# Order of the first splits and copies, and the width of the warm-up matmuls, in a gated scan with a binary FFN

## The edit

Three edits. On ScalarE the first half of hT_hi is copied ahead of W_in's second split. On VectorE the first two tiles of rows are scaled ahead of W_in's first low part. The warm-up matmuls have 128 columns in place of 64, and their number stays 10.

```diff
@@ ScalarE
             split_in(0)
             halve_bdt()
+            x_high_first(0)
             split_in(1)
-            x_high_first(0)
             x_high_first(1)
             split_dt()
             silu("u", 0, 0)
@@ TensorE
             def busy(n):
                 for i in range(n):
-                    nc.tensor.matmul(wide[0][:, 0:P // 2], ones[:], ones[:, 0:P // 2], start=True, stop=True)
+                    nc.tensor.matmul(wide[0][:, 0:P], ones[:], ones[:], start=True, stop=True)
@@ VectorE
             mean_squares(0, 0, 2)
             mean_squares(0, 2, 4)
+            scale_rows(0, 0, 2)
             split_in_low(0)
-            scale_rows(0, 0, 2)
             scale_rows(0, 2, 4)
             split_in_low(1)
             mean_squares(1)
```

## The program it belongs to

```python
h = x * rsqrt(mean(x * x, -1) + 1e-5) * w_norm          # x: 8 x 256 x 128, float32
uv = einsum('bkd,ed->bke', h, W_in)                     # W_in: 512 x 128
u, z = silu(uv[..., :256]), uv[..., 256:]
lam = sigmoid(einsum('bki,ji->bkj', u, W_dt) + b_dt)
s_t = lam_t * s_{t-1} + (1 - lam_t) * u_t               # scan over the 256 positions
x = layernorm(x + (x + einsum('bki,di->bkd', s * silu(z), W_out)))
# binary FFN: bw = mean(|w|, axis 1) * sign(w)
x = layernorm(x + (x + gelu(x @ bw1.T + b1) @ bw2.T + b2))
```

## Baseline

| | before |
|---|---|
| time, median of 3 (range) | 71.31 us (70.84 to 71.55) |
| profiled execution: time, span | 71.43 us, 69.3 us |
| TensorE matmul busy | 63.1 us, 91% |
| VectorE busy | 57.4 us, 83% |
| ScalarE busy | 51.7 us, 75% |
| GpSimd busy | 23.1 us, 33% |
| W_in's first low part on VectorE (L845) | at 4.86 us, 0.48 us |
| W_in's second split on ScalarE (L373) | at 5.30 us, 0.51 us |
| W_in's second low part on VectorE (L845) | at 6.34 us, 0.48 us |
| first projection (L632) | at 7.04 us |
| first silu (L406) | at 10.69 us |

### Its profile

One profiled execution on the slowest core, in us unless ns is written; L12 is line 12 of the kernel. 1 busy time (PEld: TensorE's weight loads), 2 busy tenths in 40 slices (PEclk: granted clock), 3 DMA queues, 4 the chain that ended last, 5 costly groups with the idle time before them and its releaser, 6 DMA issues. The chain is left out here.

```text
span 69.3 us, 1292 instructions
## 1 busy us (share of the span) xinstructions
PE 63.1 (91%) x360; PEld 51.8 (75%) x360; DVE 57.4 (83%) x170; ACT 51.7 (75%) x98; POOL 23.1 (33%) x44
## 2 busy tenths in 40 slices
PE   4998999999999999999789999999998999999600
PEld 4994998574888977879464489799985869999500
DVE  0078995699999999999997999999999797646960
ACT  5135508999999983984999989999759999593400
POOL 5044408310000000089029100019771601766740
PEclk9999999999999999999999999999999999999996
DMA  0799998000000000000000000000000005006243
GB/s 0 199 242 304 314 343 225 2 0 0 5 9 0 0 0 0 0 5 0 0 0 0 0 0 0 9 0 0 0 0 0 5 0 151 9 0 168 59 129 98
DMA packets 7190, 3.95 MB, mean 57 GB/s; under 512 B 912, under 2 KB 6928, under 8 KB 7184
## 3 DMA queue, kind: packets, MB, share of 16 engines
q1 hardware_dynamic: 6896, 3.87, 19.3%
q10 hardware_dynamic: 288, 0.00, 0.2%
HBM read 2.82 MB, written 1.05 MB: 56 GB/s over the span
## 5 line engine op out<-in xcount | busy, mean ns | idle before, releaser
L315 POOL TENSOR_TENSOR rstd<-mv,minus_half 128x4 f32<-128x4 f32 x4 | 6.4, 1604 | 26.1 <-DVE mv L932 26.1
L406 ACT ACTIVATE hid<-wide,b_sb,alpha 128x512 f32<-128x512 f32 x16 | 11.3, 791 | 0.8 <-PE wide L697 0.8
L712 PE MATMUL rows<-bw2T,hid 128*128 128x128 f32 x96 | 11.4, 276 | 0.0
L712 PEld LDWEIGHTS rows<-bw2T,hid 128*128 128x128 f32 x96 | 11.1, 192 | 0.4 <-issue 0.4
L908 DVE TENSOR_TENSOR_SCAN s<-lam,s 128x512 f32<-128x512 f32 x8 | 9.7, 1214 | 0.0
L320 POOL TENSOR_TENSOR rstd<-mv,minus_half 128x2 f32<-128x2 f32 (+2 forms) x7 | 5.8, 827 | 7.8 <-DVE mv L983 7.8
L679 PEld LDWEIGHTS rows<-wout_sb,z 128*128 128x128 f32 x64 | 7.6, 192 | 0.5 <-issue 0.2
L679 PE MATMUL rows<-wout_sb,z 128*128 128x128 f32 x64 | 7.8, 275 | 0.0
L664 PE MATMUL wide<-u,wdt_sb 128*128 128x512 f32 x16 | 7.4, 592 | 0.0
L695 PE MATMUL wide<-x1T_hi,sign 128*128 128x512 f32 x16 | 7.2, 449 | 0.0
L839 DVE CUSTOM_DVE_ANT_0 square<-x_sb 128x128 f32<-128x128 f32 x16 | 3.7, 287 | 3.9 <-DMA x_sb<-in_x 3.9
(11 more groups left out here) (94 smaller groups left out, 141.7 us busy)
## 6 DMA issues: line engine op xcount, KB each, us to landing
x_sb<-in_x SPq DMA_DIRECT2D x3, 256.0 KB, 4.4
w_sb<-in_w SPq DMA_DIRECT2D x2, 256.0 KB, 5.4
out_y<-v SPq DMA_DIRECT2D x2, 256.0 KB, 2.5
out_y<-v SPq DMA_DIRECT2D x3, 128.0 KB, 1.8
x_sb<-in_x SPq DMA_DIRECT2D x2, 128.0 KB, 2.7
win_sb<-in_W_inT SPq DMA_DIRECT2D x2, 128.0 KB, 2.8
wdt_sb<-in_W_dtT SPq DMA_DIRECT2D x1, 256.0 KB, 4.1
w1T_sb<-in_w1T SPq DMA_DIRECT2D x1, 256.0 KB, 4.9
```

Of the source, the lines that this page charges most:

```text
L315: nc.gpsimd.tensor_tensor(rstd1[:, g], mv1[:, g, :, 1], minus_half[:], ALU.pow).then_inc(rstd1_ready, 1)
L406: nc.scalar.activation(dst, wide[i % BANKS][:], func, **more).then_inc(chunk_taken, 1)
L712: last = nc.tensor.matmul(dst[:, j - a], hid[:, g % 2, c, j * P:(j + 1) * P], bw2T[:, c], start=(c == 0 and not residual), stop=(c == HC - 1))
```

## On the chip

Faster: a run takes 1.1% less time than it did.

The changed kernel takes 70.48 us (median of 4, 70.34 to 70.61), against 71.28 us before. The ratio is 0.9893, with a 95% interval of 0.9845 to 0.9942. The profiled execution took 70.48 us with a span of 68.5 us, against a span of 69.3 us before.

The account below looks back on a forecast made before the run. The prediction took the chain from the first rows' scale through transposes and hT_hi to TensorE's first projections, beside a nearly gapless VectorE, as the bound: 71.3 - 0.7 = 70.6 us, range 69.8 to 71.6.

Parts of the forecast that it names:

- a clock that stays low: TensorE without an earlier clock: gain of 0.2 us or nothing; with transposes held back and group 1 delayed, 71.9 us.
- The denser warm-up would bring 2.4 GHz ahead of the first projections: TensorE's head: if 2.4 GHz comes before 7 us, the first projections, 0.41 us each until about 10.3 us, save over 1 us.
- Doubling the columns would cost at most 0.5 us: TensorE's warm-up: 64 columns took 0.215 us each, 128 take 0.24 us at the low level, at most 0.5 us more altogether.
- Scaling the first rows first would bring xs 0.3 us forward: VectorE's head: xs started at 5.25 us behind W_in's low part, with factors ready at 4.92 us; scaled first, done about 0.3 us earlier.
- the reason given: First projection on TensorE: it follows the first xs, done about 0.3 us earlier, and the first hT_hi.
- would delay VectorE by 0.7 us: Split moved behind the hT_hi copy: free for ScalarE, but VectorE's second low part and groups 1 to 3 come roughly 0.7 us later.
- About 0.7 us of gain would be left at hT_lo of group 1: VectorE idled 1.45 us before hT_lo of group 1 at 12.78 us; with its work 0.7 us later, about 0.7 us of gain remains.
- The gain would reach the end: Behind hT_lo of group 1 both engines are nearly full, so the 0.7 us was expected to reach the end, giving 70.6 us.

## Afterwards

### Why the prediction was right, and which steps missed

The main cause of the result is the clock of TensorE, which rose at 4.09 us in place of 10.08 us. With the warm-up widened from 64 to 128 columns and nothing else changed, the kernel took 69.94 us against 71.75 us before, 2.5% less (recorded ratio 0.9710, 0.9664 to 0.9757), and with both reorderings and the narrow warm-up it stood still, as the prediction said for a clock that stays low (0.9985, 0.9929 to 1.0041). The reordering on ScalarE costs part of the gain, so that the whole change ended at 0.9893 (0.9845 to 0.9942), 70.48 us against the 70.6 us that were predicted.

- **The denser warm-up would bring 2.4 GHz ahead of the first projections: right.** They took 0.28 us each in place of 0.41 us, and the first silu came at 9.64 us in place of 10.69 us, over a microsecond earlier, as was said. The first entries of the record of the clock agree with the durations in all six traces. With 10 warm-up matmuls of 128 columns they are at 4.09 us (the whole change), 4.63 us (the width alone) and 4.97 us (the change without ScalarE's move); they are at 10.08 us in the kernel before, 10.78 us with the reorderings alone and 11.19 us with 5 warm-up matmuls. (The profile's clock column shows 1.00 ahead of these entries too, where nothing is recorded, and is of no use in the head. The prediction put the rise before the change at about 10.3 us, which was 0.2 us late.) The prediction had this step as a condition, "if the denser warm-up brings 2.4 GHz", without a row that showed it; the run with the width alone shows it. The Trainium skill (TensorE: Matmul & The Clock Gate, What's actually happening) says that "the default state is throttled, and activity releases the throttle"; the two traces agree, with the same number of warm-up instructions at the same spacing of 0.21 us and only the columns of each doubled. With 5 warm-up matmuls of 128 columns, half the length and 2.2 us ahead of the transposes, the profiled execution had its projections at 0.41 us again (ratio 0.9938, 0.9892 to 0.9985).
- **Doubling the columns would cost at most 0.5 us: it cost 0.10 us, and nothing that the kernel waited for.** That bound came from 0.12 us for one instruction of 128 columns at the high level, doubled. At the low level the starts stayed 0.21 us apart with either width, but for the first two, which were 0.37 in place of 0.27 us apart, and the weight load beside each matmul had a median of 333 ns in both. The warm-up then ended earlier than before, as its last instructions ran at the high level, and TensorE stood idle for 0.75 us before the first transposes.
- **Scaling the first rows first would bring xs 0.3 us forward: wrong, it brought 0.12 us, and no gain at all where the second rows arrived earlier.** xs, the scaled rows that the transposes take, started at 5.13 us against 5.25 us. With only the width changed it started at 5.08 us, behind the low part. The step took the time at which GpSimd's factors were done, 4.92 us, as the start; in the changed kernel the factors were done at 5.02 us and xs started 0.11 us later. The low part of W_in stands behind the squares on VectorE, and in the traced execution before these had waited 0.40 us for the second rows' transfer, so that it started at 4.86 us; in the run with the width alone it started at 4.54 us and was out of the way by 5.02 us.
- **The first projection came 0.37 us earlier than before (6.67 against 7.04 us), but not for the reason given.** Only 0.12 us of it are the earlier xs. The transposes ran in 0.29 us each in place of 0.43 us at the higher clock, and with the width alone the first projection also started at 6.67 us.
- **W_in's second split (ScalarE's rounding of z's 256 columns), moved behind the hT_hi copy, would delay VectorE by 0.7 us: right in kind, and the size in part by luck.** VectorE waited 0.74 us for the split, and the squares of group 1 started at 7.43 us, before at 6.74 us, which is 0.69 us. But the transfer of W_in's second half landed at 5.93 us in this execution and at 5.28 us in the traced one before. In the two runs with the wide warm-up and the split ahead of the copy, it landed at 5.73 and 6.05 us and the squares started 1.03 and 1.04 us behind it; in the whole change they started 1.50 us behind it. By these the move accounts for about 1.50 - 1.04 = 0.46 us of the 0.69 us, an estimate from three traces, and the later landing for the rest.
- **About 0.7 us of gain would be left at hT_lo of group 1: right.** The 1.45 us that VectorE had idle there vanished, less the 0.69 us of delay, which gives 0.76 us; the trace shows 12.78 - 11.94 = 0.84 us, as the work between took 4.51 us in place of 4.59 us. (hT_lo of group 1 is VectorE's low part of the second 512 rows.) This is what sets the size. With the fast projections VectorE runs without idle time from the squares of group 1 to this hT_lo, and the stretch is 4.51 us in all three kernels that have the early clock: 7.43 to 11.94 us in the whole change, 7.09 to 11.60 us without ScalarE's move, 6.76 to 11.27 us with the width alone. So whatever delays the squares is paid in full, the landing of W_in's second half included, and TensorE's earlier start buys nothing more.
- **The gain would reach the end: right.** From hT_lo of group 1 to the end of the span it is 56.5 to 56.6 us in all six traces, with spans from 67.8 to 69.6 us.

The share of each reordering is known in part. Without ScalarE's move the kernel took 70.12 us (ratio 0.9732, 0.9686 to 0.9779), which clearly differs from the ratio of the whole change, so ScalarE's move is what costs. That does not differ clearly from the width alone (0.9710), and in the traces the squares of group 1 start 0.33 us later than with the width alone where W_in's second half lands 0.32 us later. Scaling the first rows first is thus neither a gain nor a loss that these runs show. Why the landing differs, from 5.28 to 6.05 us over the six traces, stays open; with one trace of each kernel it can't be told from chance.

### What to carry to other kernels

A warm-up is judged by the first real matmuls behind it: where they take 0.41 us and the same ones later take 0.28 us, as in this kernel, it has not done its work. Then try wider instructions first, as 128 columns cost only 0.10 us more than 64 here, and nothing that was waited for. Before an engine's operation is moved forward, look who waits for the operation that it overtakes: here the copy that was moved forward fed an engine with time to spare, and the split that it pushed back fed the one that set the pace. And before a delay between two traces is put down to the order, compare when the transfers landed: here 0.65 us lay between the two.

### What the runs showed of the hardware that was not expected

- TensorE ran the warm-up of 64 columns without a pause from 1.0 to 5.5 us, and the clock did not rise until 10.08 us; with 128 columns in the same rhythm it rose at 4.09 us.
- At the low clock a float32 warm-up instruction costs the same 0.21 us with 64 and with 128 columns, and its LDWEIGHTS has a median of 333 ns in both. The Trainium skill (TensorE: Matmul & The Clock Gate, Back-to-back issue gap) says that in a stream of weight loads and matmuls both set the spacing; the 0.21 us, unchanged with twice the columns, fits it.
- The kernels whose profiled execution had slow first projections spread widely over their executions: 70.80 to 72.28 us for the kernel before (19 executions), 70.89 to 71.97 us for the reorderings alone (10), 70.71 to 71.86 us with 5 warm-up matmuls (10). Those with fast ones hardly spread, over 4 executions each: 70.34 to 70.61 us for the whole change, 69.74 to 70.20 us with the width alone and 70.04 to 70.22 us without ScalarE's move. The Trainium skill (TensorE: Matmul & The Clock Gate, What's actually happening) says that the number of slow matmuls at the start differs between runs of one kernel, which would make such a spread; only one execution of each kernel was traced, so this is not shown here. Within the warm-up the clock did not always rise at the same place: at 4.09, 4.63 and 4.97 us in the three kernels with 10 matmuls of 128 columns, whose last warm-up instruction started at 4.7, 4.9 and 5.1 us.
